# First attention: turning the collected outputs back with ordinary products of 36 columns, both query tiles in one visit of the shared PSUM bank

## The edit

For each batch the eight transposes in two visits become eight ordinary products in one visit. Each has the same 128 x 128 block of `avs` as weights, and as the moving operand the 4 x 9 wanted columns of the identity. The 2 x 16 x 9 results stand side by side in `ps_m`; VectorE takes one reciprocal of 32 sums and one multiplication of 256 columns in place of two of each. ONT and O move to earlier slots.

```diff
         def slots(ph):
             s = {(g, 1, 1): "MT" for g in range(1, NG)} | {(0, 2, 0): "MT"}
-            s |= {(1, 2, 1): "AVT0", (1, 3, 1): "AVT1", (2, 0, 1): "ONT", (2, 2, 1): "V", (2, 3, 1): "O",
+            s |= {(1, 2, 1): "AVT", (1, 3, 1): "ONT", (2, 0, 1): "O", (2, 2, 1): "V",
                   (3, 0, 0): "XT", (3, 2, 0): "Q", (1, 0, 0): "K"}
...
 # TensorE
-                elif what in ("AVT0", "AVT1"):
-                    q = int(what[-1])
-                    bank = turned_in(what, ph, bt)
-                    if bank is ps_m:
-                        take_misc(sig["on_done"], cnt.at("on_done", ph, bt, q))
+                elif what == "AVT":
+                    take_misc(sig["on_done"], cnt.at("on_done", ph, bt))
                     wait(pe, "av_read", cnt.at("av_read", ph, bt, NG - 1))
-                    for g in range(NG):
-                        mm = pe.transpose(bank[:, 128 * g:128 * (g + 1)], avs[:, g, 128 * q:128 * (q + 1)], ident[:, :])
+                    used = ident[:, :].rearrange("p (h r) -> p h r", h=HG)[:, :, 0:DH + 1]
+                    for q in range(QT):
+                        for g in range(NG):
+                            at = (DH + 1) * (H * q + HG * g)
+                            mm = pe.matmul(ps_m[:, at:at + HG * (DH + 1)].rearrange("p (h r) -> p h r", h=HG), avs[:, g, 128 * q:128 * (q + 1)], used, start=True, stop=True)
                     mm.then_inc(sig["avt_ready"], 1)
...
-                for what, own in (("AVT0", ()), ("AVT1", (0, 1)), ("ONT", (2, 3)), ("O", ())):
+                for what, own in (("AVT", (0, 1)), ("ONT", (2, 3)), ("O", ())):
...
 # VectorE
-                if what in ("AVT0", "AVT1"):
-                    q = int(what[-1])
-                    wait(dve, "avt_ready", cnt.at("avt_ready", ph, bt, q))
+                if what == "AVT":
+                    wait(dve, "avt_ready", cnt.at("avt_ready", ph, bt))
                     wait(dve, "ont_ready", cnt.at("ont_ready", ph, bt) - 1)
-                    src = turned_in(what, ph, bt)[:, :].rearrange("p (h r) -> p h r", h=H)
-                    link(dve.reciprocal(rsum[:, q, :].rearrange("p (h o) -> p h o", o=1), src[:, :, DH:DH + 1]))
-                    dve.tensor_tensor(o_n[:, q, :].rearrange("p (h d) -> p h d", h=H), src[:, :, 0:DH],
-                                      rsum[:, q, :].rearrange("p (h o) -> p h o", o=1).to_broadcast([128, H, DH]), ALU.mult)\
-                       .then_inc(sig["on_done"], 1)
+                    src = ps_m[:, 0:QT * H * (DH + 1)].rearrange("p (h r) -> p h r", h=QT * H)
+                    sums = rsum[:, :, :].rearrange("p q (h o) -> p (q h) o", o=1)
+                    link(dve.reciprocal(sums, src[:, :, DH:DH + 1]))
+                    dve.tensor_tensor(o_n[:, :, :].rearrange("p q (h d) -> p (q h) d", h=H), src[:, :, 0:DH],
+                                      sums.to_broadcast([128, QT * H, DH]), ALU.mult).then_inc(sig["on_done"], 1)
```

More of the change, by code:

```diff
@@ L90, in att_counts @@
     if ph == "A0":
-        n |= dict(q_ready=1, q_read=1, q_hi_done=1, q_lo_done=1, var_done=1, rstd_done=1, inner_done=1)
+        n |= dict(q_ready=1, q_read=1, q_hi_done=1, q_lo_done=1, var_done=1, rstd_done=1, inner_done=1,
+                  avt_ready=1, on_done=1)
     else:
@@ L412, in build @@
         score_bank = {ph: score_order(ph) for ph in TAIL}
-        def turned_in(what, ph, bt):
-            return ps_av if what == "AVT1" and bt.b == B - 1 else ps_m
         def chance(ph, g, n):
@@ L1264, in misc @@
                     take_misc(sig["ont_read"], cnt.at("ont_read", ph, bt))
-                    wait(pe, "on_done", cnt.at("on_done", ph, bt, 1))
+                    wait(pe, "on_done", cnt.at("on_done", ph, bt))
                     for q in range(QT):
@@ L1769, in first_attention @@
                             what = slots(ph).get((g, n // 2, n % 2))
-                            if what in ("AVT0", "AVT1", "O") and p:
+                            if what in ("AVT", "O") and p:
                                 misc(what, ph, p, x_tok[:, p.b * QT:(p.b + 1) * QT, :])
@@ L1773, in first_attention @@
                 result_statistics(end + -1, 3)
-                for what in ("AVT0", "AVT1", "O"):
+                for what in ("AVT", "O"):
                     misc(what, ph, end, x_own)
```

## What the kernel has to compute

```python
def _L0_xattn_ref(q, k, v, wq, bq, wk, bk, wv, bv, wo, bo):   # shortened
    q, k, v = split(q @ wq + bq), split(k @ wk + bk), split(v @ wv + bv)   # 16 heads of 8
    attn = softmax(q @ k^T / sqrt(8))
    out = attn @ v                       # 16 heads x 8 columns, back to 128 columns
    return out @ wo + bo
x = x + _L0_xattn_ref(_layernorm(x), ctx_1024, ctx_1024, ...)
```

## Where the time went without the edit

| | |
|---|---|
| time, median of 3 runs | 589.92 us (589.5 to 590.85) |
| profiled execution: its own time | 589.04 us |
| its span on the slowest core (core 4) | 587.2 us |
| PE busy, whole span | 528.4 us (90%) |
| DVE busy, whole span | 364.8 us (62%) |
| PE busy from 80 to 257 us (steady part of A0) | 170.75 of 177 us |
| DVE busy from 80 to 257 us | 147.65 of 177 us |
| ACT busy from 80 to 257 us | 143.63 of 177 us |
| granted TensorE clock from 80 to 257 us | 1.00 |

### Profiler output for the unedited kernel

The page is one execution under the profiler, slowest core; times in us unless marked ns, Lnnn a source line. Parts: engine busy times, 40 slices in busy tenths (PEclk is TensorE's granted clock), DMA queues, the critical chain, the costliest instruction groups (busy, mean ns, idle before and its releaser), DMA issues.

```text
span 587.2 us, 11238 instructions; the slowest of 8 cores (575.2 to 587.2 us)
## 1 busy us (share of the span) xinstructions
PE 528.4 (90%) x4200; PEld 308.8 (53%) x4200; DVE 364.8 (62%) x926; ACT 319.3 (54%) x608; POOL 159.7 (27%) x342
## 2 busy tenths in 40 slices
PE   5649899999999999997789989999989989899995
PEld 2324555555555655553334349934444469353594
DVE  4637799897988888556868224267145256671343
ACT  2016678888888887845615545416632433165441
POOL 5233345334434422123021304011011313113040
PEclk9999899999999999999989599999999699996998
DMA  5817172736296380004240000070010000910000
GB/s 152 229 59 204 62 182 86 206 110 181 74 256 189 111 223 21 2 1 142 109 127 1 1 1 2 1 215 2 26 47 1 2 0 1 244 46 1 0 1 10
DMA packets 42401, 48.88 MB, mean 83 GB/s; under 512 B 6566, under 2 KB 26300, under 8 KB 42348
## 3 DMA queue, kind: packets, MB, share of 16 engines
q1 hardware_dynamic: 42348, 48.17, 28.7%
HBM read 35.11 MB, written 13.04 MB: 82 GB/s over the span
## 4 chain that ended last, share of the span: by engine, by line
PE 72%; DVE 10%; issue 7%; ACT 5%; DMA 2%; SPq 2%; POOL 2%; POOLq 0%; DVEq 0%; ACTq 0%
PE ps_av L1198 15%; PE ps_s L1128 13%; PE ps_t L1094 9%; PE ps_s L1521 5%; PE ps_t L1500 4%; DVE mx L1648 4%; PE ps_t L1180 3%; PE ps_t L1141 3%; PE ps_t L1224 2%; PE ps_t L1210 2%; PE ps_t L1229 2%; PE ps_t L1167 1%; PE ps_s L1500 1%; PE ps_t L1261 1%; ACT prob L862 1%
## 5 line engine op out<-in xcount | busy, mean ns | idle before, releaser
L1648 DVE TENSOR_REDUCE mx<-ps_s 128x1 f32<-128x512 f32 x320 | 203.5, 684 | 49.5 <-PE ps_s L1128 48.7
L862 ACT ACTIVATE prob<-ps_t 128x512 f32<-128x512 f32 x256 | 139.3, 598 | 29.0 <-PE ps_t L1141 27.0
L1128 PE MATMUL ps_s<-kst,qst 32*128 32x512 f32 (+2 forms) x384 | 125.3, 507 | 12.3 <-DVE mx L1648 9.8
L1198 PE MATMUL ps_av<-prob,vaug 128*32 128x256 f32 (+1 forms) x1472 | 107.5, 407 | 0.9 <-ACT avs L928 0.5
L1128 PEld LDWEIGHTS ps_s<-kst,qst 32*128 32x128 f32 x384 | 52.9, 191 | 80.1 <-issue 35.9
L1094 PE MATMUL ps_t<-ident_b 128*128 128x512 bf16 x262 | 76.9, 395 | 4.4 <-DVE own_veps L1604 4.4
L879 ACT ACTIVATE prob<-ps_t 128x1024 f32<-128x1024 f32 (+1 forms) x56 | 55.1, 994 | 42.6 <-PE ps_t L1180 42.6
L1141 PE MATMUL ps_t<-qmx,kst 32*128 32x256 f32 x512 | 71.0, 339 | 0.8 <-ACT prob L862 0.7
L710 POOL CAST mpart<-mx 128x8 bf16<-128x8 f32 x48 | 10.8, 226 | 197.4 <-DVE mx L1648 147.5
L1198 PEld LDWEIGHTS ps_av<-prob,vaug 128*32 128x32 f32 x1472 | 38.7, 113 | 31.6 <-issue 5.3
L1141 PEld LDWEIGHTS ps_t<-qmx,kst 32*128 32x128 f32 x512 | 43.4, 189 | 3.7 <-ACT prob L862 1.5
(11 more groups left out here) (288 smaller groups left out, 763.8 us busy)
## 6 DMA issues: line engine op xcount, KB each, us to landing
kst<-k_parts SPq DMA_DIRECT2D x32, 256.0 KB, 4.4
k_parts<-k_hi SPq DMA_DIRECT2D x22, 256.0 KB, 3.3
w_ffn<-in_F_w SPq DMA_DIRECT2D x18, 256.0 KB, 4.2
qst<-q_parts SPq DMA_DIRECT2D x32, 128.0 KB, 4.9
kst<-k_parts SPq DMA_DIRECT2D x3, 1024.0 KB, 5.5
k_parts<-k_lo SPq DMA_DIRECT2D x11, 256.0 KB, 4.0
ctxT<-in_ctxT SPq DMA_DIRECT2D x8, 256.0 KB, 3.4
q_parts<-q_hi SPq DMA_DIRECT2D x16, 128.0 KB, 2.4
```

The lines of the kernel that those rows point to most:

```text
L862: nc.scalar.activation(dst[:, S * kt:S * kt + w], ps_t[TURN[unit(ph, g, n) % 8]][:, 0:w], ACT.Exp).then_inc(sig["exp_done"], 1)
L1128: pe.matmul(ps_s[bank][:, 0:nk], q_strips[strip, g, q * 128:(q + 1) * 128], kst[bt.parity][strip, g, 0:nk], start=True, stop=True).then_in ...
L1198: mm = pe.matmul(ps_av[32 * j:32 * j + 32, q0:S], vaug[p][:, kt, HG * g + j, :], prob[:, buf, j, S * kt:S * (kt + 1) - q0], start=(kt == 0 ...
L1648: dve.tensor_reduce(mx[:, buf, i:i + 1], src, AX.X, ALU.max, negate=True).then_inc(sig["max_done"], 1)
```

## Expected

TensorE bounds the first attention. Longer turns less give-backs cost +0.6 us a batch, 8 x 0.6 = 4.8 us, less about 0.8 us hidden: +4 us, 594.0 us, 8 times in 10 between 589.0 and 598.0 us.

## Measured

Run time went up by 1.4%.

| | before | after |
|---|---|---|
| time, median of 4 runs | 590.38 us (589.5 to 592.12) | 598.5 us (596.67 to 601.36) |
| profiled execution: its own time | 589.04 us | 601.36 us |
| its span on the slowest core | 587.2 us (core 4) | 599.6 us (core 0) |
| PE busy, whole span | 528.4 us | 541.8 us |
| first turn to start of the first feed-forward layer, by core | 182.3 to 184.1 us | 188.1 to 193.9 us |

The ratio of the times is 1.0143 (95% interval 1.0085 to 1.0201): the change makes the kernel slower by about 8 us. The last row of the table, called the stretch, is the yardstick of the rest of this text. It runs, on each core, from the first turn of a batch to the first product of the feed-forward layer that follows (the transpose of a maximum), so that it holds all that the change touches and none of the start.

What follows compares the result with a forecast made beforehand.

Steps and rivals of the forecast that it cites:

- Sixteen loads for eight, and fewer columns do not help: Turn of a batch: eight products become sixteen instructions with sixteen loads, 1.8 us for 0.9 us of TensorE, despite fewer columns.
- A give-back of 0.3 us a batch: One bank visit, VectorE's saved work and shorter wait at O, against its longer-turn wait, cut 0.9 to 0.6 us a batch.
- 0.8 us hidden besides: First attention: about 0.8 us of the added 4.8 us falls where TensorE waits for VectorE's maxima anyway.
- TensorE at full clock throughout: First attention, 80 to 257 us: PE busy 170.75 of 177 us at full clock; no cost counted for slower clock.
- The other side: Rival: VectorE's maxima hold the attention loop; 6.4 us saved less 3 us of loads showing, 586.5 us; chance of faster 0.14.

## Looking back

### Why the prediction had the direction right and the size wrong

The main cause of the slowdown, from 590.4 to 598.5 us, is that an ordinary f32 product is two instructions with a load of 128 x 128 weights each, where a transpose is one, in a stage that TensorE bounds. With the eight transposes of the kernel before made ordinary products and nothing else changed, the kernel took 595.4 us against 589.87 us. The second cause is TensorE's clock, which falls behind some of the turns. It makes about a third of the loss, by an estimate from the time between a core's first turn and the feed-forward layer behind the attention (the stretch): 182.4 us before, 188.1 us on the core without falls, 191.2 us in the mean of the cores. The forecast was slower, 594.0 us, with a range of 589 to 598 us; the measured 598.5 us lies just above it.

**Sixteen loads for eight, and fewer columns do not help: right.** The forecast priced the turn of a batch, which brings the collected outputs back to token order, at 1.8 us instead of 0.9 us, from 0.11 us a load. Measured were 1.91 us for the turn, and 25.94 us before against 26.87 us after from turn to turn on a core without a fall: 0.93 us a batch. That the second number is so near to the forecast's 0.9 us is in part luck: the two visits before took 0.58 and 0.59 us, 1.17 us and not 0.9 us, so that the turn itself grew by 0.74 us, and the other 0.2 us came at other steps.

**A give-back of 0.3 us a batch: wrong; 0.8 us hidden besides: right in kind, too small.** For the switching of one visit, the saved work of VectorE and its shorter wait at the output step the forecast took off 8 x 0.3 = 2.4 us. With transposes put back into the new single visit, in the new slots, the kernel took 590.66 us against 590.12 us, and the stretch 182.3 us in the median against 182.4 us before. So nothing of this came back as time. The waits show where VectorE's share went: on core 4 from 80 to 257 us its wait at the output step fell from 7.9 to 1.0 us, but it waited 5.1 us for the longer turn, and its wait for scores rose from 17.9 to 21.6 us. VectorE was fed by TensorE, and what it saved it spent waiting. On TensorE the single visit of eight transposes was 0.15 us shorter than the two before (1.02 us against 1.17 us), but from turn to turn it was 25.98 us against 25.94 us: as much came on at the score products. Why is open.

The forecast took another 0.8 us off where TensorE waits for VectorE's maxima anyway. Eight turns at 0.93 us would have made 7.4 us, but without a fall of the clock the stretch was longer by 188.1 - 182.4 = 5.7 us, so that 1.7 us did not show. The largest part of this lay in the first batch, which on core 4 took 27.22 us before and 27.14 us after, from its turn to the next; the rest lay in the last ones. What hid it there was not measured. So without the falls the sum is 7.4 - 0 - 1.7 = 5.7 us, where the forecast's was 7.2 - 2.4 - 0.8 = 4 us.

**TensorE at full clock throughout: the step that failed most.** The forecast took the granted clock of 1.00 from the kernel before and put the price of a slower clock at nothing. In the changed kernel the clock fell to 0.50 behind 12 of the 56 turns inside the stream, and the sixteen value products that follow took 1.93 us instead of 1.07 us. From turn to turn such a batch took 27.48 us on core 0 and 26.33 us on core 4 without a fall, 1.15 us more. In the mean of the eight cores the stretch was 191.2 us, 3.1 us above the core with no falls, and on the slowest core 193.9 us, 5.8 us above it. Of the 3.1 us the twelve falls make 1.9 us (12 x 1.24 us over eight cores). The rest, 1.2 us, lies behind the last turn, where the clock fell on six of eight cores; there it also fell on three cores in the kernel before and on six with 128 moved columns, though for about three microseconds and not, as on four cores here, about seven. So that rest is only in part the change's. As the slowest core makes the time, the spread counts and not the mean alone. With 128 columns moved by each of the same sixteen instructions the clock of no core fell from 80 to 260 us, the stretch was 188.7 to 189.3 us, and the kernel took 595.68 us, beside 599.68 us for the changed kernel in the same comparison. What TensorE did before a fall was sixteen products of 36 columns in a row, busy by the profile all the while. Why the clock fell behind 12 such turns and not behind the other 44 stays open.

The Trainium skill, page "TensorE: Matmul & The Clock Gate", Part 1, says that the gate has two states, half and full clock, by how busy the engine has lately been. The trace agrees on the states: around the fall on core 0 the windows of a microsecond show 1.00 and 0.50, with 0.69 and 0.61 only where a change lies inside one. The same page's section "Why this matters for your kernels" would avoid drops in mid-kernel by leaving no idle gaps between bursts of matmuls. The trace differs: in the two microseconds before the fall at 222 us PE was busy 0.99 and 1.00 of the time and PEld 0.99 and 0.96, and the measurement decides.

**The other side, VectorE's maxima hold the loop and the loads hide, 586.5 us: refuted.** The forecast's rival let 3 us of the loads show and gave 6.4 us back. Of the loads 5.7 us showed, and nothing came back.

### What to carry to other kernels

Count instructions and weight loads before columns: here an f32 transpose made an ordinary product doubled both, and moving 36 columns instead of 128 gave back only 0.08 us of a turn of 1.99 us, as sixteen loads set the pace. A busy TensorE is not yet a TensorE at full clock: where a change puts many narrow products in a row, look at the granted clock behind them in windows of a microsecond, core by core, since the slowest core takes the worst of them. And time saved on an engine that waits for another came back as a longer wait; put the old operation into the new order to see what the order alone is worth.

### What the runs showed of the hardware that was not expected

- A moving operand read with a step of 32 f32 elements doubled the time of an instruction: sixteen of 128 columns took 3.74 us from the first to the scores behind them, against 1.99 us with the same columns stored side by side, and eight transposes 1.89 us against 1.02 us. The Trainium skill, page "SBUF — State Buffer", in its note on SBUF "cachelines", says that an access which crosses to a new 16-byte line pays a penalty; here every element did, and the trace agrees in direction, with a factor of 1.9 for the turn.
- The falls of the clock differ from core to core and from execution to execution of one program: 12 and 11 of 56 turns in two executions, in part on the same cores, and once a fall that lasted 23.9 us, from 250.0 us on, with PE busy in nearly all of it (14.45 of the 15 us from 260 us on). With 128 moved columns in the same sixteen instructions there was none behind the 56 turns inside the stream.
